# Norm, weight rounding, x rounding and up-projection of a quantised feed-forward in one block, w_out rounded alongside, first down-projection group by tiles

## The diff under test

The load issue, the norm, the rounding of x and w_in, and the up-projection become one block, so an engine goes on as soon as its own semaphores let it. The maximum of x is taken from the normalised rows before they are turned; these rows lie in a part of `hidden`. x is split by groups of 512 rows and no longer by halves of the features. The maximum of w_out is taken after the four splits, and GpSimd rounds w_out while the up-projection runs; GpSimd then also adds b_out to the residual, and only after that makes the all-reduce of the hidden maximum. The hidden maximum is taken in 8 reductions of 2048 elements a partition and no longer in 32 of 512. In the down-projection, the first group is rounded by tiles of 128 rows. The up-projection's loops are written out.

```diff
...
-            loaded = start_loads(k, "q_w", [(w_in[:], w_in_v), (w_out[:], w_out_v), (b_in[:], b_in_v),
-                                            (b_out[:], b_out_v)])
-            layer_norm(k, "q")
...
+            XN = hidden[:, 0:2, :].rearrange("p f n -> p (f n)").rearrange("p (t d) -> p t d", d=D)
...
             block = inner.enter_context(nc.Block())
...
+            @block.sync
+            def _(sp):
+                sp.dma_start(w_in[:], w_in_v).then_inc(w_in_loaded, 16)
+                sp.dma_start(b_in[:], b_in_v).then_inc(b_loaded, 16)
+                sp.dma_start(w_out[:], w_out_v).then_inc(w_out_loaded, 16)
+                sp.dma_start(b_out[:], b_out_v).then_inc(b_loaded, 16)
+
+            def pe_rows(pe, g):
+                pe.wait_ge(xn_ready, GT * (g + 1))
+                for c in range(NC):
+                    n = g * NC + c
+                    if n >= 2:
+                        pe.wait_ge(xn_copied, n - 1)
+                    for q in range(GT):
+                        ins = pe.transpose(px[:, c, q * P:(q + 1) * P], XN[:, g * GT + q, c * P:(c + 1) * P], k.ident[:])
+                    ins.then_inc(xn_turned, 1)
...
+            def pe_weights(pe):
+                pe.wait_ge(w_in_loaded, 16)
...
+            def pe_weights_back(pe):
                 pe.wait_ge(w_rounded, 1)
...
+            def pe_up(pe, g, f):
+                n = g * NF + f
+                if n >= 4:
+                    pe.wait_ge(gelu_done, n - 3)
+                else:
+                    pe.wait_ge(w_copied, 4)
...
+                ins.then_inc(summed, 1)
+
+            @block.tensor
+            def _(pe):
+                pe_rows(pe, 0)
+                pe_weights(pe)
+                for g in range(1, NG):
+                    pe_rows(pe, g)
+                pe_weights_back(pe)
+                pe.wait_ge(w_int_ready, NC)
+                for g in range(NG):
+                    pe.wait_ge(x_ready, g + 1)
+                    for f in range(NF):
+                        pe_up(pe, g, f)
+
+            def act_rows(act, g):
+                for c in range(NC):
+                    act.wait_ge(xn_turned, g * NC + c + 1)
+                    act.copy(XNT[:, c, g * GN:(g + 1) * GN], px[:, c, :]).then_inc(xn_copied, 1)
+
+            def act_high(act, g):
+                act.wait_ge(x_split, g + 1)
+                act.activation(x_hi[:, :, g * GN:(g + 1) * GN], XNT[:, :, g * GN:(g + 1) * GN], ACT.Identity, scale=256.0,
+                               bias=sc[:, 10:11]).then_inc(x_high, 1)
...
             def _(act):
+                act.preload_act_table(ACT.Sqrt)
+                act.wait_ge(var_ready, 1)
+                act.activation(root, var, ACT.Sqrt).then_inc(root_ready, 1)
+                act.preload_act_table(ACT.Gelu)
+                act_rows(act, 0)
...
+                for g in range(1, NG):
+                    act_rows(act, g)
...
                 act.wait_ge(minus_round, 1)
-                for c in range(NC):
-                    act.wait_ge(x_split, c + 1)
-                    act.activation(x_hi[:, c, :], XNT[:, c, :], ACT.Identity, scale=256.0,
-                                   bias=sc[:, 10:11]).then_inc(x_high, 1)
+                act_high(act, 0)
+                act_high(act, 1)
+                act.wait_ge(b_loaded, 32)
+                for n in range(NG * NF):
+                    g, f = n // NF, n % NF
+                    act.wait_ge(summed, n + 1)
+                    act.activation(hidden[:, f, g * GN:(g + 1) * GN], ps[:, n % 4, :], ACT.Gelu,
+                                   bias=b_in[:, f:f + 1], scale=sum_scale[:, f:f + 1]).then_inc(gelu_done, 1)
+                    if n in (3, 7):
+                        act_high(act, 2 + n // 4)
...
+                pool.wait_ge(b_loaded, 32)
+                pool.tensor_tensor(k.X[:], k.X[:], b_out[:].unsqueeze(1).broadcast_to([P, NT, D]),
+                                   ALU.add).then_inc(bias_added, 1)
+                pool.wait_ge(max_step, 2 * NG + 1)
+                pool.partition_all_reduce(sc[:, 6:7], sc[:, 5:6], P, bass.bass_isa.ReduceOp.max).then_inc(max_step, 1)
 
...
-                v.tensor_reduce(sc[:, 0:1], XNT[:], AX.XY, ALU.max, apply_absolute_value=True).then_inc(x_max, 1)
-
-                v.wait_ge(*loaded)
-                link(v.tensor_reduce(w_amax[:, 0, :], w_out[:], AX.X, ALU.max, apply_absolute_value=True))
...
-                v.tensor_scalar(w_amax[:, 0, :], w_amax[:, 0, :], 1.0 / 127.0, None, ALU.mult).then_inc(out_scales, 1)
-
-                v.wait_ge(copied, 4)
+                row_statistics(v, None if k.stats_made else k.X, k.stats, work, stats_done, ln_step, var_ready, root_ready)
+                k.stats_made = False
+                for t in range(NT):
+                    v.tensor_scalar(XN[:, t, :], k.X[:, t, :], mean[:, t:t + 1], rstd[:, t:t + 1],
+                                    ALU.subtract, ALU.mult).then_inc(xn_ready, 1)
+                v.wait_ge(xn_ready, NT)
+                v.tensor_reduce(sc[:, 0:1], XN[:], AX.XY, ALU.max, apply_absolute_value=True).then_inc(x_max, 1)
+
+                v.wait_ge(w_copied, 4)
...
-                for c in range(NC):
-                    link(v.tensor_scalar(xq[:, c, :], XNT[:, c, :], sc[:, 3:4], ROUND, ALU.mult, ALU.add))
-                    v.tensor_scalar(XNT[:, c, :], xq[:, c, :], 1.0 / 256.0, ROUND - ROUND / 256.0,
+                v.wait_ge(xn_copied, NG * NC)
+
+                def split(g):
+                    cols = slice(g * GN, (g + 1) * GN)
+                    link(v.tensor_scalar(xq[:, :, cols], XNT[:, :, cols], sc[:, 3:4], ROUND, ALU.mult, ALU.add))
+                    v.tensor_scalar(XNT[:, :, cols], xq[:, :, cols], 1.0 / 256.0, ROUND - ROUND / 256.0,
                                     ALU.mult, ALU.add).then_inc(x_split, 1)
 
-                for c in range(NC):
-                    v.wait_ge(x_high, c + 1)
-                    v.scalar_tensor_tensor(out=x_lo[:, c, :], in0=xq[:, c, :], scalar=ROUND, in1=x_hi[:, c, :],
+                def low(g):
+                    cols = slice(g * GN, (g + 1) * GN)
+                    v.wait_ge(x_high, g + 1)
+                    v.scalar_tensor_tensor(out=x_lo[:, :, cols], in0=xq[:, :, cols], scalar=ROUND, in1=x_hi[:, :, cols],
                                            op0=ALU.subtract, op1=ALU.subtract).then_inc(x_ready, 1)
...
-        summed, gelu_done, max_step = k.sem("q_summed"), k.sem("q_gelu_done"), k.sem("q_max_step")
-        with ExitStack() as inner:
-            ps = k.psum("q_ps", [P, 4, GN], FP32, inner)
-            block = inner.enter_context(nc.Block())
-
...
-                with pe.Fori(0, NG) as g:
-                    for f in range(NF):
-                        pe.wait_ge(gelu_done, g * NF + f + 1)
-                        n = 0
...
-                with v.Fori(0, NG) as g:
-                    for f in range(NF):
-                        v.wait_ge(gelu_done, g * NF + f + 5)
-                        v.tensor_reduce(absmax[:, bass.ds(g * NF + f, 1)], hidden[:, f, bass.ds(g * GN, GN)],
-                                        AX.X, ALU.max, apply_absolute_value=True).then_inc(max_step, 1)
-                v.wait_ge(max_step, NG * NF)
...
+                split(0)
+                split(1)
+                low(0)
+                split(2)
+                low(1)
+                split(3)
+                v.wait_ge(w_out_loaded, 16)
+                link(v.tensor_reduce(w_amax[:, 0, :], w_out[:], AX.X, ALU.max, apply_absolute_value=True))
+                link(v.tensor_scalar(w_amax[:, 0, :], w_amax[:, 0, :], 1e-8, None, ALU.max))
+                link(v.reciprocal(w_amax[:, 1, :], w_amax[:, 0, :]))
+                link(v.tensor_scalar(w_amax[:, 1, :], w_amax[:, 1, :], 127.0, None, ALU.mult))
+                v.tensor_scalar(w_amax[:, 0, :], w_amax[:, 0, :], 1.0 / 127.0, None, ALU.mult).then_inc(out_scales, 1)
+                low(2)
+                low(3)
+                for h in range(2 * NG):
+                    g, f0 = h // 2, h % 2 * HALF
+                    v.wait_ge(gelu_done, HALF * (h + 1))
+                    v.tensor_reduce(absmax[:, h:h + 1], hidden[:, f0:f0 + HALF, g * GN:(g + 1) * GN],
+                                    AX.XY, ALU.max, apply_absolute_value=True).then_inc(max_step, 1)
+                v.wait_ge(max_step, 2 * NG)
+                v.tensor_reduce(sc[:, 5:6], absmax[:, 0:2 * NG], AX.X, ALU.max).then_inc(max_step, 1)
...
-                round_group(0, 0)
-
-                for t in range(NT):
-                    v.tensor_tensor(k.X[:, t, :], k.X[:, t, :], b_out[:], ALU.add).then_inc(step2, 1)
-                v.wait_ge(step2, 4 + NT)
+                def round_tile(q, half):
+                    cols = slice(q * P, (q + 1) * P)
+                    if half == 0:
+                        v.tensor_scalar(hidden[:, :, cols], hidden[:, :, cols], sc[:, 8:9], ROUND,
```

(79 more changed lines are left out.)

## The computation

```python
def quantize_w8_per(w, axis):
    amax = jnp.clip(jnp.max(jnp.abs(w), axis=axis, keepdims=True), 1e-08, None)
    scale = 127.0 / amax
    return jnp.clip(jnp.round(w * scale), -128.0, 127.0) / scale
def quantize_a16(x):
    amax = jnp.clip(jnp.max(jnp.abs(x)), 1e-08, None)
    scale = 32767.0 / amax
    return jnp.clip(jnp.round(x * scale), -32768.0, 32767.0) / scale
W_in_sim = quantize_w8_per(W_in, axis=0)      # 256 x 1024
W_out_sim = quantize_w8_per(W_out, axis=1)    # 1024 x 256
hidden = jax.nn.gelu(quantize_a16(x) @ W_in_sim + b_in, approximate=False)
out = quantize_a16(hidden) @ W_out_sim + b_out
...
x = x + _L0_ffn_ref(_layernorm(x, axis=-1), L0_ffn_W_in, L0_ffn_b_in, L0_ffn_W_out, L0_ffn_b_out)
```

## Where the time went without the edit

| what | us |
|---|---|
| median of 3 runs (2130.63 to 2135.03) | 2134.78 |
| profiled execution's own time | 2131.66 |
| its span in the trace | 2129.9 |
| the sublayer, from its first load (214.47) to the next sublayer's first load (366.03) | 151.6 |
| GpSimd, first pass over w_out (L1781), 8 instructions | 12.35 |
| GpSimd, second pass over w_out (L1785), 8 instructions | 9.06 |
| GpSimd, product of 128x2048 f32 elements in the sublayer before (L355), each | 3.878 |
| VectorE, first rounding of a hidden group of 128x4096 (L1892) and second (L1896), each | 2.35 |
| VectorE, adding b_out to 16 tiles (L1910) | 5.45 |
| VectorE, maximum of 128x512 hidden values (L1864) and of 128x2048 weights (L1795) | 0.69 and 2.27 |

### Its profile

One profiled execution on the slowest core, in us unless ns is written; L12 is line 12 of the kernel. 1 busy time (PEld: TensorE's weight loads), 2 busy tenths in 40 slices (PEclk: granted clock), 3 DMA queues, 4 the chain that ended last, 5 costly groups with the idle time before them and its releaser, 6 DMA issues. The chain is left out here.

```text
span 2129.9 us, 23941 instructions
## 1 busy us (share of the span) xinstructions
PE 1630.7 (77%) x8035; PEld 999.1 (47%) x8036; DVE 1083.9 (51%) x1962; ACT 685.6 (32%) x1177; POOL 403.1 (19%) x418
## 2 busy tenths in 40 slices
PE   5999188778895389998563999957998744069997
PEld 4998147632232346665330222334565533046665
DVE  5988673589982611113544888734223474821111
ACT  1111240327772632222240666534222221012221
POOL 3542400230000054112312000000000620023332
PEclk8999589879897589999885999989999975579999
DMA  3000100000003411111247121020000306014441
GB/s 102 1 2 1 42 0 23 1 1 1 1 1 122 163 45 45 46 45 47 92 171 186 31 61 31 2 55 0 1 0 0 114 10 178 0 25 116 116 118 20
DMA packets 107035, 107.39 MB, mean 50 GB/s; under 512 B 35424, under 2 KB 88480, under 8 KB 106688
## 3 DMA queue, kind: packets, MB, share of 16 engines
q1 hardware_dynamic: 97168, 88.27, 13.9%
q0 software_dynamic: 9776, 17.93, 3.8%
HBM read 77.58 MB, written 28.31 MB: 50 GB/s over the span
## 5 line engine op out<-in xcount | busy, mean ns | idle before, releaser
L922 ACT ACTIVATE m_PT<-m_pst 128x1024 f32<-128x1024 f32 x128 | 127.8, 1023 | 120.8 <-PE m_pst L863 120.8
L947 DVE TENSOR_REDUCE m_m<-m_ring 128x1 f32<-128x512 f32 x256 | 157.1, 680 | 14.4 <-PE m_ring L816 12.1
L1194 ACT ACTIVATE r_PT<-r_pst 128x512 f32<-128x512 f32 x256 | 136.1, 605 | 66.4 <-PE r_pst L1142 66.3
L1218 DVE TENSOR_REDUCE r_mx<-r_ring 128x2 f32<-128x1024 f32 x128 | 151.6, 1217 | 11.3 <-PE r_ring L1096 8.8
L816 PE MATMUL m_ring<-m_KA,m_QA 97*128 97x512 bf16 x256 | 94.7, 419 | 53.2 <-DMA m_QA<-m_ones 43.4
L3199 DVE TENSOR_TENSOR ee_y<-ee_py,e_b 128x256 f32<-128x256 f32 x32 | 13.6, 424 | 218.4 <-PE ee_py L3141 218.4
L2338 DVE TENSOR_TENSOR ce_av<-ce_gl,ce_pu 128x512 f32<-128x512 f32 x40 | 27.5, 687 | 181.6 <-ACT ce_gl L2306 181.6
L3131 PE MATMUL ee_ps<-ee_xgT,e_W 128*128 128x512 f32 x256 | 113.8, 603 | 0.9 <-ACT ee_xgT L3169 0.9
L3141 PE MATMUL ee_py<-e_W,ee_hid 128*128 128x256 f32 x512 | 112.6, 381 | 1.2 <-ACT ee_hid L3177 0.8
L3141 PEld LDWEIGHTS ee_py<-e_W,ee_hid 128*128 128x128 f32 x512 | 96.6, 190 | 16.4 <-issue 1.8
L2708 POOL COPY s_qT<-XNT 128x256 f32 x16 | 6.4, 397 | 513.8 <-DMA s_beta<-in_L_xattn_beta_dram 513.8
(11 more groups left out here) (682 smaller groups left out, 3368.6 us busy)
## 6 DMA issues: line engine op xcount, KB each, us to landing
e_W<-in_L_ffn_W_dram SPq DMA_DIRECT2D x16, 1024.0 KB, 9.7
m_q_rows<-m_pieces SPq DMA_DIRECT2D x24, 256.0 KB
m_k_rows<-m_pieces SPq DMA_DIRECT2D x24, 256.0 KB
m_QA<-m_q_rows SPq DMA_DIRECT2D x16, 384.0 KB
m_KA<-m_k_rows SPq DMA_DIRECT2D x16, 384.0 KB
c_results_by_slot<-ce_ys SPq DMA_DIRECT2D x40, 128.0 KB, 1.7
c_Wg<-in_L_ffn_Wg_dram SPq DMA_DIRECT2D x1, 4096.0 KB, 13.8
c_Wu<-in_L_ffn_Wu_dram SPq DMA_DIRECT2D x1, 4096.0 KB, 24.4
```

The lines of the kernel that those rows point to most:

```text
L922: act.activation(PT[:, p, j, :, :].rearrange("p a s -> p (a s)"), pst[:, n % 2, :], ACT.Exp, scale=0.25).then_inc(exp_done, 1)
L947: v.tensor_reduce(m[:, Q % 2, n % 4, n // 4:n // 4 + 1], bank(at), AX.X, ALU.max).then_inc(ring_free, 1)
L1194: act.activation(PT[:, kc, j, :], pst[:, n % 3, :], ACT.Exp, scale=0.25).then_inc(exp_done, 1)
L1218: v.tensor_reduce(mx[:, Q % 2, qt, 2 * pair:2 * pair + 2], ring[:, at % 2, :, :], AX.X, ALU.max).then_inc(place_free, 1)
```

## Expected

The prediction took the sublayer's dependent chain, with TensorE standing until the up-projection, as the bound. 28 - 1.6 - 2 + 2.7 made about 27 us, taken as 26: 2108.5 us, range 2103 to 2115.

## On the chip

The kernel now needs 1.6% less time.

The kernel takes 2099.47 us (median of 4 runs, 2096.12 to 2104.49) where it took 2134.8; the ratio is 0.9844, 95% interval 0.9824 to 0.9864. The changed sublayer, from its first load to the next sublayer's first load, went from 151.56 to 123.92 us in the profiles, 27.64 less. The whole span went from 2129.9 to 2097.4, 32.5 less, so 4.9 us came from instructions that the change leaves as they were.

The account below looks back on a forecast made before the run.

Parts of the forecast that it names:

- the wait for w_out's rounding: Up-projection started 11.3 us after the last x part was ready, behind GpSimd's second w_out pass and a table load; gap goes.
- the loads' own block: Start of the sublayer: the norm began 5.7 us after the first load was issued; it can now start with the loads.
- the maximum of w_out: Ahead of the up-projection: this maximum and its scalars, 2.27 us plus about 0.7, leave the path.
- The gaps ahead of the up-projection: Four gaps before the up-projection go and splitting x by groups helps; together about 28 us, counted nearly in full.
- the maximum of x behind the turned rows: After the norm: the maximum of x started 3.1 us after the normalised rows were done; it now follows them.
- x split by groups: Start of the up-projection: the first matmul can follow one group of four, estimated at 5 to 6 us.
- The reason given: Nothing runs beside the dependent chain: TensorE stands from the norm's transposes until the up-projection starts at 267.66 us.
- The longer last maximum: End of the up-projection: the last hidden maximum covers 2048 elements (2.27 us), not 512 (0.69); 1.6 us given back.
- GpSimd's chain ahead of the all-reduce: Two w_out passes (18 to 22 us) and the b_out addition (7.8) end between 272 and 276; 2 us given back.
- The first group rounded by tiles: Start of the down-projection: rounding the first tile alone lets it start about 2.7 us sooner.
- that the sublayer's sum is the kernel's difference: Whole kernel: the sublayer's sum of about 27 us, taken as 26, was used as the kernel's gain.
- The forecast way to the other side: Short waits keep TensorE at 1.2 GHz through up-projection and first down group; with GpSimd late, about 2145 us; slower 0.02.

## Afterwards

### Why the prediction was right in its mechanism and wrong in its time

**The main cause.** The time fell because the changed sublayer went from 151.56 to 123.92 us, and 17.0 of these 27.6 us lie between the first rounding of x and the first up-projection weights (21.50 to 4.49 us). Before, the up-projection's block could not begin until GpSimd had rounded all of w_out. With the wait for w_out's rounding put back into the new kernel, and nothing else changed, the sublayer took 141.07 us, 17.1 more: its first matmul came 19.5 us later, and 3.2 of that came back because the all-reduce no longer started late behind the hidden maximum. By the trace before, 11.25 of the 17.0 us are that wait, with the end of the block and a table load of 1.28 us behind it (256.40, where the last part of x was ready, to 267.65); the other 5.76 are the splitting of x by groups, which lets the first matmul follow one group of four. No run separates these two, as the wait put back also holds the matmuls of the first group. The other parts are the loads' own block (5.6 us; moved alone into the norm's block they shortened the sublayer by 6.55), the maximum of x taken before the rows are turned (3.1), the maximum of w_out off the path (3.05) and the first down-projection group rounded by tiles (2.7).

**The gaps ahead of the up-projection: right.** The forecast summed 5.7 us (the loads' own block), 3.1 (the maximum of x behind the turned rows), 3.0 (the maximum of w_out), 11.3 (the wait for w_out's rounding) and 5 to 6 (x split by groups) to about 28. Measured were 5.60 + 3.10 + 3.05 + 17.01 = 28.8, the last figure being the 11.3 and the splitting by groups together. Counting them in full was sound: the up-projection started that much sooner. The reason given, that TensorE stands from the norm's transposes until the up-projection, is not quite what the trace shows: it also turned w_in, 1.94 us from 231.39 and 1.89 us from 245.27, beside the chain on VectorE.

**The longer last maximum: mis-sized.** 1.6 us were to be given back, as the last reduction now covers 2048 elements and no longer 512. From the first up-projection weights to the end of the maximum it took 32.93 us, 0.35 more than before. The extra maximum is there (2.29 us for 0.69), but TensorE's granted clock was 1.00 from 240.48 us on, with the first weights at 237.08, where before it stood at 0.50 from 267.66 to 273.40. A granted clock of 0.50 is 1.2 GHz and 1.00 is 2.4; a tile takes 1.7 us at the lower and 0.86 at the higher, so the stretch at the lower clock, 3.40 us and not 5.74, gave back about 1.2 us. That was no part of the forecast.

**GpSimd's chain ahead of the all-reduce: wrong in mechanism, near in size by luck.** The forecast had GpSimd's two passes over w_out and the b_out addition end between 272 and 276, and took 2 us for the all-reduce that waits behind them; it came to 3.2. They ended at 267.66, ahead of the maximum at 270.01; the passes took 5.58 + 9.05 us and not 18 to 22, the addition 8.86 and not 7.8. The 3.35 us between maximum and all-reduce came from a pause of 5.71 us between the elementwise work and the all-reduce. With the addition back on VectorE, the all-reduce followed the maximum by 0.14 us and the sublayer took 120.64 us (the whole kernel 2102.58, so nothing of it is left in the kernel's time). The trace before showed such a pause, 6.81 us of "issue" on GpSimd after the first all-reduce; the forecast did not count it as a cost that would come again.

**The first group rounded by tiles: right.** The down-projection was to start 2.7 us sooner behind its all-reduce; it started 2.68 sooner.

**The step that failed: that the sublayer's sum is the kernel's difference.** The forecast took its sum of about 27 us, as 26, off the measured 2134.78, and so put the scatter of the base and any change in the other stages at nothing. The sum itself missed the sublayer's 27.64 us by little. Three terms make up the 9.0 us between 2108.5 and 2099.5. First, the base: 2134.78 was the median of three runs, while later medians of the same kernel were 2131.2 (16 runs), 2131.4 (23) and 2131.6 (12), so 3.4 us of it did not repeat; the profiled execution before, 2131.66, already stood near these. From a base of 2131.4 the forecast would have been 2105.1. Second, 1.3 us in the sublayer: 2108.5 lies 26.3 below the base, and the sublayer gave 27.6. Third, about 4.3 us in stages whose instructions did not change (2131.4 - 2099.5 = 31.9, less 27.6); the scatter of the runs leaves about 2 us of doubt on this figure. The forecast took these stages as constant. They are not: the unchanged first sublayer took between 212.67 and 217.18 us in eight profiles. Most of the third term fits the first part of the last sublayer: 151.8 and 150.7 us in two profiles of the kernel before, 147.4 and 147.5 in two of the kernel after. All but 0.1 of the 3.8 us between the means of these pairs lies in its first 18 us. There 64 matmuls started 3.8 and 3.4 us after the part began where they started 1.7 and 1.8 after the change, because a small weight landed later, and they took 13.8 us where they took 11.7 and 12.2, because the granted clock was at 0.50 from their start or at once after it, where after the change it stood at 1.00 for their first 1.8 to 2.4 us.

**Is that last term the change's own?** Not settled. An earlier start of the later stages does not explain it: with the wait for w_out's rounding put back, that part of the last sublayer started only 2.7 us earlier than before the change and took 147.3 us all the same, and with the sublayer 3.3 us shorter still (120.64) the rest of the kernel took 1979 us against 1973 and 1976. The clock's share does not go with the merged block: merged, but held to 149.5 us, the 64 matmuls took 13.7 us, close to the 13.8 before the change. The landing's share may: the matmuls started at 1.7 to 1.8 us in all five profiles with the merged block, at 2.15 in the old blocks with only the loads moved, and at 3.4 and 3.8 in the kernel before. No run tests why. What can be said is that the sublayer's 27.6 us repeat (124.22 the second time), and that most of the last term is made of a load's landing and the clock.

**The range.** 2103 to 2115 allowed for errors in the sublayer's terms and for none in the base or in the rest, which varied by 8 us between profiles. The forecast way to the other side, TensorE at 1.2 GHz through the whole up-projection, did not come: the granted clock was 0.50 from 237.08 to 240.48 us and 1.00 from there to 270.

### What to carry to other kernels

A block that begins only when every engine has left the one before it makes work that nobody needs yet a part of the path: look for the wait ahead of the first matmul, and at what the next stage reads of what it waits for. When one stage is changed, forecast that stage and compare its length in the traces. Take the base from as many runs as there are, and leave the unchanged stages a scatter of their own, here some us in 2000.

### What the runs showed of the hardware

- A GpSimd pause lies between an all-reduce and elementwise work, in either order: 6.69, 6.81 and 7.24 us from the all-reduce to the first pass over w_out in three profiles of the old blocks, 5.71 and 5.96 from the addition of b_out to the all-reduce in two of the kernel after. It runs from the end of the last instruction, not from the release of the next: with 11.3 us between the two it cost nothing. Where a block begins in between, it seems to run from there: before the change GpSimd had been idle for 52 us, and still its first all-reduce came 5.79 us after the block's first instruction on VectorE (231.42 to 237.21), 1.37 us after its input was ready.
- GpSimd's first pass over w_out (the same 8 instructions) took 11.90 to 12.35 us in three profiles while VectorE worked on w_in and x from SBUF to SBUF nearly all the time, 5.58 to 5.69 in three beside two two-input operations (1.25 and 1.23 us) and the first 0.4 us of a reduction, and 3.66 and 3.68 in two with VectorE idle; the second pass took 9.05 to 9.07 in all eight, beside reductions or with VectorE idle. The Trainium skill, page "SBUF — State Buffer", section "SBUF: two separate sides", says that VectorE in certain modes or with two SBUF inputs and GpSimd exclude one another at a shared port; the three times of the first pass agree with that in direction, while the second pass was never timed against such work.
- The same instructions on the same data took 212.67 to 217.18 us ahead of the changed sublayer. The last 32 transposes of that stage took 3.71 us at a granted clock of 1.00 (profile after) and 5.13 in a stretch with 0.74 (profile before).
- 64 small matmuls of the last sublayer took 13.82 us at a granted clock of 0.50 throughout, and 11.69 where the first 22 ran at 1.00. The load of 8 KB that they wait for landed 1.6 to 3.8 us after its issue.
